# Four evacuation banks, evacuations first in a tick, and query evacuations on ScalarE in a fused attention and feed-forward kernel

**Profile.** How to read it: one execution, slowest core, us unless ns; L and a number is a source line. 1 busy time by engine, 2 the same in 40 slices (tenths; PEclk the granted TensorE clock), 3 DMA queues, 4 the chain that set the end, 5 groups by cost and what they waited for, 6 DMA issues and landing times.

```text
span 2979.9 us, 44801 instructions; the slowest of 8 cores (2963.8 to 2979.9 us)
## 1 busy us (share of the span) xinstructions
PE 2513.3 (84%) x14768; PEld 1028.7 (35%) x14768; DVE 1211.1 (41%) x1798; ACT 1350.5 (45%) x1883; POOL 608.7 (20%) x1001
## 2 busy tenths in 40 slices
PE   1477888887788898877888877878999999999997
PEld 0222333232232223333333333333444444444443
DVE  4775574666775623354434444421012012012112
ACT  2145667673456667644544445464221231231230
POOL 5011111001110102344444344454000000000000
PEclk9678999998899999887888888887999999999999
DMA  5311233333434331232222222163612112112011
GB/s 146 95 53 69 79 111 106 130 112 122 148 105 132 108 103 57 84 107 75 96 82 71 89 80 69 58 193 95 232 54 79 38 53 85 32 54 85 18 53 50
DMA packets 121135, 268.89 MB, mean 90 GB/s; under 512 B 21504, under 2 KB 26624, under 8 KB 120912
## 3 DMA queue, kind: packets, MB, share of 16 engines
q1 hardware_dynamic: 105472, 214.10, 22.1%
q0 software_dynamic: 14384, 47.72, 5.4%
q10 hardware_dynamic: 1056, 4.19, 0.4%
HBM read 191.52 MB, written 78.64 MB: 91 GB/s over the span
## 4 chain that ended last, share of the span: by engine, by line
PE 67%; DVE 11%; issue 9%; ACT 7%; DMA 4%; POOL 1%; DVEq 0%; ACTq 0%; SPq 0%; POOLq 0%
PE ps L853 15%; PE ps L840 15%; PE ps L680 8%; PE ps L798 6%; PE ps L625 6%; PE ps L781 6%; PE ps L808 4%; ACT arena L872 2%; DMA arena<-x 2%; PE ps L649 2%; ACT arena L882 2%; DVE arena L1141 1%; DMA arena<-W_fc 1%; PE ps L727 1%; ACT arena L885 1%
## 5 line engine op out<-in xcount | busy, mean ns | idle before, releaser
L872 ACT ACTIVATE arena<-ps 128x1024 bf16<-128x1024 f32 (+2 forms) x768 | 738.0, 974 | 631.5 <-PE ps L781 629.6
L1322 POOL TENSOR_SCALAR_AFFINE_SELECT arena<-arena 128x256 bf16<-128x256 bf16 x512 | 238.5, 474 | 1369.6 <-ACT arena L872 1368.6
L853 PE MATMUL ps<-arena 128*128 128x512 bf16 x2048 | 443.3, 379 | 0.0
L840 PE MATMUL ps<-arena 128*128 128x512 bf16 x2048 | 443.3, 379 | 0.0
L680 PE MATMUL ps<-arena 128*128 128x512 bf16 x1024 | 337.1, 445 | 30.1 <-DVE arena L1183 10.4
L781 PE MATMUL ps<-arena 64*128 64x512 bf16 (+2 forms) x1984 | 309.0, 346 | 51.2 <-ACT arena L872 49.0
L798 PE MATMUL ps<-arena 128*64 128x512 bf16 (+2 forms) x1984 | 323.3, 362 | 19.4 <-DVE arena L1118 17.6
L1296 DVE SCALAR_TENSOR_TENSOR arena<-ps,arena 128x512 f32<-128x512 f32 x64 | 44.2, 691 | 717.2 <-PE ps L853 717.2
L625 PE MATMUL ps<-arena 128*128 128x512 bf16 x1024 | 309.8, 415 | 24.3 <-DVE arena L1203 10.2
L808 PE MATMUL ps<-arena 128*64 128x512 bf16 (+3 forms) x1664 | 307.8, 379 | 0.0
L1000 ACT ACTIVATE arena<-ps,arena 128x512 bf16<-128x512 f32 x256 | 175.1, 687 | 249.1 <-PE ps L840 249.0
(11 more groups left out here) (119 smaller groups left out, 2357.5 us busy)
## 6 DMA issues: line engine op xcount, KB each, us to landing
arena<-W_fc SPq DMA_DIRECT2D x64, 512.0 KB, 3.6
arena<-W_proj SPq DMA_DIRECT2D x64, 512.0 KB, 4.8
arena<-x SPq DMA_DIRECT2D x32, 512.0 KB, 4.0
wqT<-arena SPq DMA_DIRECT2D x64, 256.0 KB, 2.1
arena<-x POOLq DMA_DIRECT2D x32, 512.0 KB, 4.9
out<-arena POOLq DMA_DIRECT2D x32, 512.0 KB, 5.6
arena<-xnT SPq DMA_DIRECT2D x15, 1024.0 KB, 5.3
xnd<-arena SPq DMA_DIRECT2D x32, 256.0 KB, 2.1
```

The lines of the kernel that those rows point to most:

```text
L840: i = t.matmul(bank(fk % 4), wfcT[:, fk, k, :], fx[sp % 2][:, :, k, :], start=(k == 0), stop=(k == 7))
L853: i = t.matmul(bank(4 + n % 4), h2[:, fk, 128 * tci:128 * (tci + 1)], wpjT[:, 4 * half:4 * half + 4, fk // 8, fk % 8, :], start=(fk == 0), ...
L872: s_.activation(ptb[n % N_PT][:, :, q0:q1], ps[:, 1024 * (n % 2):1024 * (n % 2 + 1)].rearrange("p (h q) -> p h q", h=2)[:, :, q0:q1], AF.E ...
L1322: i = p.affine_select(out=ap, in_=ap, pattern=[[0, 2], [1, 128]], compare_op=ALU.is_ge, fill=0.0, base=0, channel_multiplier=-1)
```

**Starting point.**

- time, median of 3 runs: 2982.37 us (2980.64 to 2986.12)
- time of the profiled execution: 2981.48 us
- its span, slowest core: 2979.9 us (cores: 2963.8 to 2979.9)
- TensorE busy: 2513.3 us (84% of the span)
- ScalarE busy: 1350.5 us (45%)
- VectorE busy: 1211.1 us (41%)
- GpSimd busy: 608.7 us (20%)
- TensorE on the chain that ended last: 67% of the span
- 0 to 300 us: TensorE busy 160.5 us, granted clock 0.82
- 300 to 1200 us: TensorE busy 762.3 us, granted clock 0.92

**Reference program.**

```python
xn = layernorm(x)
a  = xn + global_latent_attn(rmsnorm(xn))   # causal, keys and values through a latent of 256
s  = a + local_gqa_attn(rmsnorm(a))         # window of 256 keys
# each attention: q, k, v = projections; rope; qk_norm; softmax(q k / 8) v; times wo
h  = gelu(qat_lora_linear(xn, W_fc, A_fc, B_fc))      # weights fake-quantised to 8 bits, 1024 -> 4096
g  = silu(qat_lora_linear(h, W_proj, A_proj, B_proj)) # 4096 -> 1024
out = x + s * g
```

**Change tried.** Three things change in the static order. In the spans `FOUR` (the lead-in, 0, 4 and 8 to 16) all scores use the first pair of banks, and banks 2 and 3 join 6 and 7 for the pieces; each piece takes the bank whose last use is oldest. Evacuations come first within a tick, the softmax denominators and multiplies after them; the multiply is set a tick later, and the first value step of a pair five ticks after the last one where the pace is 3. In units whose attention is local, the projected queries are evacuated by ScalarE (a scaled copy) instead of VectorE. Beside these, the rounded weights `qw_i` have two buffers, and the weight load, rounding and conversion of a merged tile stand two to three ticks earlier.

```diff
-        _t = max(_t, V_TICK[-1] + (4 if _s[4] else 0))
+        _t = max(_t, V_TICK[-1] + ((5 if PACE[_s[0]] == 3 else 4) if _s[4] else 0))
...
+FOUR = (-1, 0, 4) + tuple(range(8, 17))
...
-        SLOT[pc] = len(SLOT)
-        ORDER.append(pc)
+        _bank = min((6, 7, 2, 3) if _c in FOUR else (6, 7), key=lambda b: LATEST[b][1] if b in LATEST else -1)
+        _before = LATEST[_bank][0] if _bank in LATEST else None
+        SLOT[pc] = (_bank, SLOT[_before][1] + 1 if _before else 0)
+        LATEST[_bank] = (pc, len(SLOT))
...
-            early = V_TICK[N0[_c] - 1 if _c < 16 else N_STEPS - 1] + 4
+            early = V_TICK[N0[_c] - 1 if _c < 16 else N_STEPS - 1] + 5
...
-        if SLOT[pc] >= 2:
-            early = max(early, DONE[ORDER[SLOT[pc] - 2]] + 1)
+        if _before:
+            early = max(early, DONE[_before] + 1)
...
+def score_pair(n):
+    return n % 2 if STEP[n][0] not in FOUR else 0
...
-    at("DVE", _t + 2, "mul", _P)
+    at("DVE", _t + 3, "mul", _P)
...
-    at("SP", _t - 8, "q_load", _i)
-    at("ACT", _t - 4, "q_round", _i)
-    at("POOL", _t - 3, "q_int", _i, 0)
-    at("POOL", _t - 2, "q_int", _i, 1)
+    at("SP", max(_t - 11, DONE[("lt", 4)] + 2), "q_load", _i)
+    at("ACT", _t - 6, "q_round", _i)
+    at("POOL", _t - 5, "q_int", _i, 0)
+    at("POOL", _t - 4, "q_int", _i, 1)
...
-    if pc[0] in ("lat", "cor"):
+    if pc[0] in ("lat", "cor") or (pc[0] == "q" and UNITS[pc[1]][1] == 1):
         at("ACT", _d + 1, *pc)
...
-URGENT = {"mul": 0, "ln": 0, "ex": 0, "mask": 0, "ln_a": 1.5}
+URGENT = {"mul": 1, "ln": 1, "ex": 1, "mask": 1, "ln_a": 2}
 def agenda(engine, tick):
-    return sorted(AGENDA[engine].get(tick, []), key=lambda it: URGENT.get(it[0], 1 if it in SLOT else 2))
+    return sorted(AGENDA[engine].get(tick, []), key=lambda it: URGENT.get(it[0], 0 if it in SLOT else 3))
...
-            if n >= 2:
-                t.wait_ge(exp_set, n - 1)
+            before = n - 1 if score_pair(n) == score_pair(max(n - 1, 0)) else n - 2
+            if before >= 0:
+                t.wait_ge(exp_set, before + 1)
...
+            elif kind == "q":
+                n, s, c, m = tile(arg[0], arg[1])
+                pc = (kind,) + arg
+                s_.wait_ge(fl_ps[fsem(pc)], fcount(pc) + 1)
+                if arg[2] == 0:
+                    s_.wait_ge(r2_set, m + 1)
+                    s_.wait_ge(nrm_set, n - 1)
+                s_.activation(qk[n % 2][:, 512 * arg[2]:512 * (arg[2] + 1)], bank(fbank(pc)), AF.Copy,
+                              scale=r2b[:, m:m + 1]).then_inc(fl_ev[fsem(pc)], 1)
```

More of the change, by code:

```diff
@@ L178, in pieces @@
     return out
+FOUR = (-1, 0, 4) + tuple(range(8, 17))
 SLOT, FIRST, DONE = {}, {}, {}
-FILL, ORDER = {}, []
+FILL, LATEST = {}, {}
+AFTER_STEPS, AFTER_PIECES = {}, {}
 EMIT = {}
@@ L193 @@
     for pc, ks in _costs:
-        SLOT[pc] = len(SLOT)
-        ORDER.append(pc)
+        _bank = min((6, 7, 2, 3) if _c in FOUR else (6, 7), key=lambda b: LATEST[b][1] if b in LATEST else -1)
+        _before = LATEST[_bank][0] if _bank in LATEST else None
+        SLOT[pc] = (_bank, SLOT[_before][1] + 1 if _before else 0)
+        LATEST[_bank] = (pc, len(SLOT))
+        if _bank < 4 and _c > 0 and _c - 1 not in FOUR and (_c, _bank) not in AFTER_STEPS.values():
+            AFTER_STEPS[pc] = (_c, _bank)
         early = T0[_c]
@@ L231, with fsem @@
         DONE[pc] = _tick
+    if _c in FOUR and _c + 1 not in FOUR and _c < 16:
+        AFTER_PIECES[N0[_c + 1] + 1 - N0[_c + 1] % 2] = [LATEST[b][0] for b in (2, 3)]
 def fbank(pc):
-    return 6 + SLOT[pc] % 2
+    return SLOT[pc][0]
+def fsem(pc):
+    return (6, 7, 2, 3).index(SLOT[pc][0])
 def fcount(pc):
-    return SLOT[pc] // 2
+    return SLOT[pc][1]
+def score_pair(n):
+    return n % 2 if STEP[n][0] not in FOUR else 0
 AGENDA = {e: {} for e in ("DVE", "ACT", "POOL", "SP")}
@@ L454, in build_program @@
     qwi = [take(2048, F32) for _ in range(2)]
-    qw_i = take(1024)
-    assert top[0] <= r_end
+    qw_i = [take(1024) for _ in range(2)]
+    assert top[0] <= r_end - 2048
     top[0] = r_end
@@ L518, in build_program @@
     xn_set, rms_ss, r1_set, xn_st = sem("xn_set"), sem("rms_ss"), sem("r1_set"), sems("xn_st", 2)
-    fl_ps, fl_ev = sems("fl_ps", 2), sems("fl_ev", 2)
+    fl_ps, fl_ev = sems("fl_ps", 4), sems("fl_ev", 4)
     xnf_in, ss_set, rs_set, nrm_set, trn_set, rope_set = (
@@ L588, in free @@
             if fcount(pc) > 0:
-                t.wait_ge(fl_ev[SLOT[pc] % 2], fcount(pc))
+                t.wait_ge(fl_ev[fsem(pc)], fcount(pc))
+            if pc in AFTER_STEPS:
+                t.wait_ge(exp_set, N0[AFTER_STEPS[pc][0]])
         def full(pc, i):
-            i.then_inc(fl_ps[SLOT[pc] % 2], 1)
+            i.then_inc(fl_ps[fsem(pc)], 1)
         def input_in(u):
             if u == 0:
-                for k in (2, 3):
+                for k in range(4):
                     pc = ("xt", 0, k)
-                    t.wait_ge(fl_ev[SLOT[pc] % 2], fcount(pc) + 1)
+                    t.wait_ge(fl_ev[fsem(pc)], fcount(pc) + 1)
             else:
@@ L637, in keyval @@
                 for lc in range(2):
-                    t.wait_ge(fl_ev[SLOT[("lat", u, lc)] % 2], fcount(("lat", u, lc)) + 1)
+                    t.wait_ge(fl_ev[fsem(("lat", u, lc))], fcount(("lat", u, lc)) + 1)
                 for j, w in enumerate((kup, vup)):
@@ L726, in correct @@
                 k = 4 * half + j
-                t.matmul(b[:, 128 * j:128 * (j + 1)], qw_i[:, 128 * k:128 * (k + 1)], id_bf, start=(j == 0), stop=False)
+                t.matmul(b[:, 128 * j:128 * (j + 1)], qw_i[i % 2][:, 128 * k:128 * (k + 1)], id_bf, start=(j == 0), stop=False)
                 yield
@@ L753, in turn_rows @@
                 src = s1b[tile(pc[1], pc[2])[0] % 2]
-                t.wait_ge(fl_ev[SLOT[o] % 2], fcount(o) + 1)
+                t.wait_ge(fl_ev[fsem(o)], fcount(o) + 1)
             free(pc)
@@ L773, in scores @@
             if n == N0[u]:
-                for pc in (("qt", u, 3), ("kt", u, 3), ("kv", u, 3)):
-                    t.wait_ge(fl_ev[SLOT[pc] % 2], fcount(pc) + 1)
-            if n >= 2:
-                t.wait_ge(exp_set, n - 1)
+                last = {}
+                for pc in [(kind, u, tci) for tci in range(4) for kind in ("kv", "qt", "kt")]:
+                    last[fsem(pc)] = max(last.get(fsem(pc), 0), fcount(pc) + 1)
+                for b in last:
+                    t.wait_ge(fl_ev[b], last[b])
+            before = n - 1 if score_pair(n) == score_pair(max(n - 1, 0)) else n - 2
+            if before >= 0:
+                t.wait_ge(exp_set, before + 1)
+            for pc in AFTER_PIECES.get(n, []):
+                t.wait_ge(fl_ev[fsem(pc)], fcount(pc) + 1)
             for kc, s0, s1, q0 in parts:
                 for h in range(2):
-                    i = t.matmul(bank(2 * (n % 2) + h)[:, s0:s1],
+                    i = t.matmul(bank(2 * score_pair(n) + h)[:, s0:s1],
                                  k1f[u // 4 % 2][64 * h:64 * h + 64, p // 4, 128 * kc:128 * (kc + 1)],
@@ L836, in pe_program @@
                     t.wait_ge(mul_set, N_PAIR)
+                    for b in LATEST:
+                        t.wait_ge(fl_ev[fsem(LATEST[b][0])], fcount(LATEST[b][0]) + 1)
                 if n >= 4:
@@ L868, in exponent @@
             q0, q1 = width(n)
+            j = score_pair(n)
             s_.wait_ge(qk_ps, n + 1)
@@ L872, in exponent @@
             s_.activation(ptb[n % N_PT][:, :, q0:q1],
-                          ps[:, 1024 * (n % 2):1024 * (n % 2 + 1)].rearrange("p (h q) -> p h q", h=2)[:, :, q0:q1],
+                          ps[:, 1024 * j:1024 * (j + 1)].rearrange("p (h q) -> p h q", h=2)[:, :, q0:q1],
                           AF.Exp, scale=0.125).then_inc(exp_set, 1)
@@ L888, in item @@
                 pc = ("lat", u, lc)
-                b = SLOT[pc] % 2
+                b = fsem(pc)
                 s_.wait_ge(fl_ps[b], fcount(pc) + 1)
@@ L893, in item @@
                     last = ("kv", u - 1, 3)
-                    s_.wait_ge(fl_ps[SLOT[last] % 2], fcount(last) + 1)
+                    s_.wait_ge(fl_ps[fsem(last)], fcount(last) + 1)
                 s_.activation(latf[:, lc, :], bank(fbank(pc)), AF.Copy).then_inc(fl_ev[b], 1)
+            elif kind == "q":
[7 more added lines that the diff above has]
+                              scale=r2b[:, m:m + 1]).then_inc(fl_ev[fsem(pc)], 1)
             elif kind == "norm_r":
@@ L1116, in item @@
                     old = ("o", u - 2, 3, 1)
-                    v.wait_ge(fl_ps[SLOT[old] % 2], fcount(old) + 1)
+                    v.wait_ge(fl_ps[fsem(old)], fcount(old) + 1)
                 v.tensor_tensor(attn_m[u % 2][:, pr, :], bank(4), rec, ALU.mult).then_inc(mul_set, 1)
@@ L1122, in item @@
                 rcol = (r1b if a == 0 else r2b)[:, m:m + 1]
+                if kind == "kv" and a == 1:
+                    v.wait_ge(r2_set, m + 1)
                 if kind == "q":
@@ L1138, in item @@
                 kv = ("kv",) + arg
```

(22 more changed lines are left out.)

**Estimate beforehand.** TensorE's in-order stream was taken to bound the attention part. From 2982 us, less 80 (idle), 25 (clock) and 20 (global spans and lead-in), plus 20 (later multiply), came 2877, say 2880 us; range 2825 to 2950.

**After the run.** The changed kernel takes 2833.45 us (median of 4 runs; before, 2981.51 us in the same comparison). In some runs one die gets a lower clock and the time is some per cent longer; ratios leave such runs out (here 3091.45 us), and the other three took 2818.03 to 2837.79 us.

What follows compares the result with a forecast made beforehand.

Steps and rivals of the forecast that it cites:

- Faster, by waits for evacuations in the local spans: Local spans: TensorE's idle time ends mostly in waits for evacuations, which four banks shorten; faster by over 0.2% given 0.87.
- the four rows of waits named: Local spans: four rows of TensorE's waits for evacuations, 82.4 us of the 145 us idle.
- About 80 of 145 us of idle time go: Local spans: TensorE idle 145 of 760 us; four banks, the new order and moved query evacuations remove about 80 us.
- the 1960 us of the forecast's row: Attention part, up to 1960 us, where the change acts and TensorE's in-order stream was taken as the bound.
- the single pair of score banks costs little: Local spans: one score pair serves all local steps, three ticks apart, so its new wait should be short.
- The clock goes from 0.84 to 0.88 and returns 25 us: Local spans: less idle time lifts TensorE's granted clock from 0.84 to about 0.88; 28 us computed, 25 us taken.
- The query evacuations on ScalarE help to shorten VectorE's bursts: Local spans: the query moves take 60 evacuations from VectorE's bursts, part of the 80 us expected.
- 20 us back in the global spans: Global spans: the order returns 15 us of the transposes' 47.0 us wait for VectorE's evacuation, and 5 in the lead-in.
- 20 us paid for the later multiply: Multiply a tick later and behind evacuations, and 45.3 us of scores waiting for exponents may grow: 20 us charged.
- the order was to take 15: Global spans: the new order takes back 15 us of the 47.0 us that transposes wait for VectorE's evacuation.

**Why the prediction was right or wrong.**

The main cause of the outcome is the two spare evacuation banks. Taking them back from the changed kernel costs 91 of the 153 us (ratio to before 0.9791), so all other changes without them bring 62 us; giving them alone to the kernel before brings 72 us (0.9758). Undoing the order costs 39 us (0.9616), and undoing the second rounded-weight buffer with its earlier ticks 36 us (0.9607). The three figures make 166 us, more than the gain, because the parts need each other: the second buffer alone, on the kernel before, brings 7 us (0.9978).

- *Faster, by waits for evacuations in the local spans.* Right. The forecast was 2880 us in 2825 to 2950; the kernel took 2833. Of the four rows of waits named (82.4 us) 2.6 us are left, because merging matmuls and transposes now run into free banks while VectorE is still in the norm of a tile.
- *About 80 of 145 us of idle time go.* Somewhat too much. In the six middle local units it went from 119.5 to 60.9 us, and in all eight, which end later than the 1960 us of the forecast's row, from 165 to 98 us, by 67 us: 20.7 to 16.2 in the first, 25.1 to 21.0 in the last. As forecast, the single pair of score banks costs little: scores wait 1.3 us for exponents in the six units.
- *The clock goes from 0.84 to 0.88 and returns 25 us.* This is the term that was mis-sized. The clock went to 0.94 in the six middle units, and busy time for the same matmuls fell by 54.4 us there and 65 us in all eight. In the kernels tried, less idle time in those six units nearly always went with a higher clock: idle 119.5, 105, 81, 72, 67.5 and 61 us with clocks of 0.84, 0.87, 0.89, 0.92, 0.91 and 0.94. It is no fixed rate: against the kernel before, each microsecond of idle time that went took 0.6 to 1.1 us of busy time along, and 0.93 us in the changed kernel. The forecast gave the clock back only a third as much as the waits. Rates to size it by stood in the profile before, 0.84 at 81% busy and 0.97 at 97%: a straight line between them, an estimate, gives 0.91 and 47 us for the forecast's own 80 us of idle time, nearer but still short of 65.
- *The query evacuations on ScalarE help to shorten VectorE's bursts.* VectorE had less to do, but nothing came of it. With them back on VectorE the kernel took the same time (ratio 0.9472 against 0.9485), although VectorE did 33 us more work in the six units. In the stretches compared, with two banks and with four, the evacuation that TensorE waited for stood behind 2.3 us of norm work, which the move leaves where it is. What the move is worth with two banks was not measured.
- *20 us back in the global spans, and 20 us paid for the later multiply.* Together nothing; measured, 26 us gained up to the first local unit on one core and 27 us as the mean of eight. The gain is mostly the order's: with the order put back that stretch takes 1235 us instead of 1215, with the banks taken back 1218 (means of eight cores). But the waits moved otherwise than forecast. Of the transposes' wait for VectorE's evacuation, 47.0 us, the order was to take 15; it fell to 23.0 us, and by the banks: 24.9 us with the order put back, 48.2 us with the banks taken back. The price charged to the later multiply was there too, and it also comes mostly with the banks: values waited 33.9 us for the multiply instead of 2.0, still 24.6 us with the order put back, and 9.4 us with the banks taken back. Scores waited 64.8 us for exponents instead of 49.0. What the order saves there is spread over many waits, and why the banks lengthen the wait for the multiply was not tested.
- *What was left out.* The forecast gave the second buffer of rounded weights no term. With that buffer and its ticks put back alone the kernel took 2864 us, 36 us more. Before the change the wait for GpSimd's conversion was 1.9 us in the six units (15.4 us in the whole kernel, 12.8 of them in the last local unit), because the bank waits hid it; with the four banks alone it grew to 35.9 us. One gate was removed and the next stood right behind it.
- *The number.* On one core the gain was 67 us of idle time and 65 us of slow matmuls in the local units, and 26 us in the global part, where the forecast had 80, 25 and 0: one term was too large and two were too small. The changed kernel lies near the fast end of the range, 2828 us by the ratio against 2825, so that the range holds it is partly luck; without the second buffer of rounded weights, which had no term, it took 2864 us.

**What to carry to other kernels.**

When a producer waits for buffers whose evacuation is late but whose evacuating engine has time to spare, add buffers; moving work off that engine brought nothing here once the buffers were there. Before counting the gain, look for the next thing that the freed piece will need (here a single input buffer whose wait read 1.9 us in the six units that gained most), and relax it in the same step, since its worth shows only then. Price idle time of TensorE together with the slow matmuls that follow it: here the two were about equal over the whole change, and between 0.6 and 1.1 us to one in its parts. When a wait gets shorter, undo the changes one at a time before naming the one that did it: the shorter wait of the transposes looked like the order's and was the banks'.

**What the runs showed of the hardware.**

The granted clock was more sensitive to idle time than expected: at 81% busy (497.5 of 617 us) it was 0.84, at 88% (443.1 of 504) 0.94. After a halt of 3.24 us, 512-column matmuls started every 455 ns, and a few microseconds later every 233 ns; the granted clock was 0.95 in the 10 us that end with the halt and 0.50 in the 5 us after. So the clock had fallen from the upper to the lower of its two levels and returned.

With all eight cores in the feed-forward, the granted clock was 1.00 over hundreds of microseconds (2100 to 2700 us on cores 1 and 3, where TensorE never stood still). Towards the end of the changed kernel's feed-forward it was 0.81 on cores 0 and 1 (core 1 from 2702 to 2822 us), between the two levels, and on none of the other six. 512-column matmuls then started every 262 ns instead of every 216, and each of the two cores lost some 20 us. What set it off is not shown.
